# Rotary embedding in a sparse attention: swapped halves of q and k by transfers across partitions in SBUF, in place of two projections

### What is the reference?

```python
def rope(x):                                   # half = 64
    x1, x2 = x[..., :half], x[..., half:]
    return concatenate([x1*cos - x2*sin, x1*sin + x2*cos], -1)
Q, K, V = split(x @ w_qkv.T + b_qkv, 3)
Q, K = rope(Q), rope(K)
iq = x @ w_iq.T + b_iq                          # 4 heads of 64
ik = x @ w_ik.T + b_ik                          # 64
iw = x @ w_iw.T + b_iw                          # 4
index_scores = einsum('bhqk,bqh->bqk', relu(iq . ik), iw)
mask = top_k(index_scores, 32)                  # per query
attn = softmax(where(mask, Q @ K.T / sqrt(128), -inf))
out = attn @ V @ w_o.T + b_o
```

### Which lines change?

The swapped copies of the q and k weights and biases are dropped: the weight tile shrinks from 10 to 8 blocks. Six results are left, in three pairs: iq0 and iq1, ik and q, k and v. TensorE issues the third pair between the turns of the two halves of the probabilities, where the fourth stood. ScalarE evicts k where swapped q and k were evicted, and v where swapped k and v were. Two transfers, issued by SP once q and k are evicted, copy partitions 64-127 of q and k to partitions 0-63 of the swapped buffers and the reverse. Each is 64 partitions of 2 KB, 128 KB. GpSimd writes the cosine product to the qr tile, waits for the transfers, multiplies by the sines and adds in place. The stores of sequence b-4 now follow the transfers of b in SP's order.

```diff
-            for st in steps(sp, B, 0, 4, 2):
-                store_rows(1, st, 0, lambda b, r: X[:, tiles(b), :])
+            def turn_halves(st):
+                b, r = st.item(0), st.slot(0, 2)
+                sp.wait_ge(b_["pje"], 6 * b + 5)
+                after(sp, b_["qr"], b - 1)
+                for lo in (0, P // 2):
+                    hi = P // 2 - lo
+                    sp.dma_start(qk[r][lo:lo + P // 2, 2:4, :], qk[r][hi:hi + P // 2, 0:2, :]).then_inc(b_["turn"][r], 16)
+
+            for st in (Step(s) for s in range(B + 4)):
+                if st.on(0, B):
+                    turn_halves(st)
+                if st.on(4, B):
+                    store_rows(1, st, 4, lambda b, r: X[:, tiles(b), :])
...
-                    pool.wait_ge(b_["pje"], 8 * b + 7)
-                    pool.tensor_tensor(qk[r][:, 0:2, :], qk[r][:, 0:2, :], const("cos").unsqueeze(1).to_broadcast([P, 2, S]),
+                    pool.wait_ge(b_["pje"], 6 * b + 5)
+                    after(pool, b_["S"], C * (b - 1))
+                    pool.tensor_tensor(qr[r][:, :, :], qk[r][:, 0:2, :], const("cos").unsqueeze(1).to_broadcast([P, 2, S]),
                                        ALU.mult).then_inc(b_["rp"], 1)
+                    pool.wait_ge(b_["turn"][r], 32 * (b // 2 + 1))
                     pool.tensor_tensor(qk[r][:, 2:4, :], qk[r][:, 2:4, :], const("sin").unsqueeze(1).to_broadcast([P, 2, S]),
                                        ALU.mult).then_inc(b_["rp"], 1)
                     add_heads(b, r, 0)
                     pool.wait_ge(b_["rp"], 2 * (b + 1))
-                    after(pool, b_["S"], C * (b - 1))
-                    pool.tensor_tensor(qr[r][:, :, :], qk[r][:, 0:2, :], qk[r][:, 2:4, :], ALU.add).then_inc(b_["qr"], 1)
+                    pool.tensor_tensor(qr[r][:, :, :], qr[r][:, :, :], qk[r][:, 2:4, :], ALU.add).then_inc(b_["qr"], 1)
...
-                    after(pe, b_["pje"], 8 * b + 2 * (pair - 1))
+                    after(pe, b_["pje"], 6 * b + 2 * (pair - 1))
                     for i in (2 * pair, 2 * pair + 1):
-                        to = bank[2 + pair % 2][:, i % 2 * S:(i % 2 + 1) * S]
-                        if i < 7:
+                        to = bank[2 + (3 * st.slot(0, 2) + pair) % 2][:, i % 2 * S:(i % 2 + 1) * S]
+                        if i < 5:
...
                     project(0)
                     project(1)
-                    project(2)
...
                     turn_probabilities(b, r, 0)
                 if st.on(0, B):
-                    project(3)
+                    project(2)
...
                 if st.on(0, B):
+                    pe.wait_ge(b_["pje"], 6 * st.item(0) + 3)
                     index_scores(0)
...
-                    projected(2)
+                    projected(2, (0,))
...
-                    projected(3)
-                    act.wait_ge(b_["pj"], 5 * (b + 1))
+                    projected(2, (1,))
+                    act.wait_ge(b_["pj"], 4 * (b + 1))
```

More of the change, by code:

```diff
@@ L139, in build @@
         WR = sb("WR", [P, E])
-        COL = sb("COL", [P, 10])
-        WB = sb("WB", [P, 10 * D])
+        COL = sb("COL", [P, 8])
+        WB = sb("WB", [P, 8 * D])
         WVO = sb("WVO", [P, D])
@@ L270, in build @@
             tails.append({k: sem(f"{n}t_{k}") for k in
-                          ("x", "st", "mv", "ve", "rs", "xf", "T", "xfT", "R", "lg")} | {
+                          ("x", "st", "xf", "T", "xfT", "R", "lg") + (("mv", "ve", "rs") if n == "a" else ())} | {
                           "store": sems(f"{n}t_store", 2), "rest": sem(f"{n}t_rest")})
@@ L282, in build @@
                "idx", "rel", "prt", "hs", "s1", "wk", "v", "pen", "S", "ttr", "exp", "PT", "prT", "PV",
-               "pinv", "xo")} | {"x": sems("b_x", 2)}
+               "pinv", "xo")} | {"x": sems("b_x", 2), "turn": sems("b_turn", 2)}
         def xrows(dram, b, lo, hi):
@@ L589, in route_tensor @@
                     pe.wait_ge(b_["row"], 1)
-                    pe.matmul(bank[3][:, 0:D], bv_rep[:, :], WB[:, 7 * D:8 * D], start=True, stop=True)
-                    pe.matmul(bank[4][:, 0:D], WB[:, 8 * D:9 * D], WB[:, 7 * D:8 * D], start=True, stop=True).then_inc(b_["wvo"], 1)
+                    pe.matmul(bank[3][:, 0:D], bv_rep[:, :], WB[:, 5 * D:6 * D], start=True, stop=True)
+                    pe.matmul(bank[4][:, 0:D], WB[:, 6 * D:7 * D], WB[:, 5 * D:6 * D], start=True, stop=True).then_inc(b_["wvo"], 1)
                 keep_clock(KEEP_ROUTE, bank[2][:, 0:P])
@@ L712, in _ @@
                         mm = pe.matmul(bank[5][:, S + c * IDX_HEADS:S + (c + 1) * IDX_HEADS], xbT[r][:, c * P:(c + 1) * P],
-                                       WB[:, 9 * D:9 * D + IDX_HEADS], start=False, stop=(c == C - 1))
+                                       WB[:, 7 * D:7 * D + IDX_HEADS], start=False, stop=(c == C - 1))
                     mm.then_inc(b_["pj"], 1)
@@ L800, in _ @@
                     xf_out(0, st.item(5), st.slot(5, 2), bank[6][:, 0:S])
-            act.activation(bv_rep[:, :], ones, ACT.Copy, scale=COL[:, 9:10]).then_inc(b_["row"], 1)
+            act.activation(bv_rep[:, :], ones, ACT.Copy, scale=COL[:, 7:8]).then_inc(b_["row"], 1)
             def route_exp(n, k):
@@ L874, in _, with projected @@
                 b, r = st.item(0), st.slot(0, 2)
[L876 to L880, removed]
+                def projected(pair, which=(0, 1)):
+                    act.wait_ge(b_["pj"], 4 * b + pair + 1)
+                    for i in (2 * pair + w for w in which):
+                        src = bank[2 + (3 * r + pair) % 2][:, i % 2 * S:(i % 2 + 1) * S]
                         if i == 3:
-                            after(act, b_["qr"], b - 1)
-                        if i < 7:
-                            dst = iq[r][:, i, :] if i < 2 else ik[r][:, :] if i == 2 else qk[r][:, (0, 2, 1, 3)[i - 3], :]
+                            after(act, b_["rp"], 2 * (b - 1))
+                        if i < 5:
+                            dst = iq[r][:, i, :] if i < 2 else ik[r][:, :] if i == 2 else qk[r][:, i - 3, :]
                             act.activation(dst, src, ACT.Identity, bias=COL[:, 2 + i:3 + i]).then_inc(b_["pje"], 1)
@@ L1348 @@
     wt = a["L0_attn_b_w_qkv"].T
-    other = np.r_[D // 2:D, 0:D // 2]
     wiq, wik = a["L0_attn_b_w_iq"].T, a["L0_attn_b_w_ik"].T
@@ L1352 @@
     wiw[:, :IDX_HEADS] = a["L0_attn_b_w_iw"].T
-    w_idx = np.concatenate([wiq, wik, wik, wt[:, :D], wt[:, :D][:, other], wt[:, D:2 * D], wt[:, D:2 * D][:, other],
-                            a["L0_attn_b_w_o"].T, a["L0_attn_b_w_qkv"][2 * D:], wiw], axis=1)
+    w_idx = np.concatenate([wiq, wik, wik, wt[:, :D], wt[:, D:2 * D], a["L0_attn_b_w_o"].T, a["L0_attn_b_w_qkv"][2 * D:], wiw], axis=1)
     bq, bk, bv = np.split(a["L0_attn_b_b_qkv"], 3)
@@ L1357 @@
     cols = np.stack([a["L0_attn_a_gamma"].reshape(D), a["L0_attn_a_beta"].reshape(D), biq[:D], biq[D:],
-                     np.concatenate([bik, bik]), bq, bq[other], bk, bk[other], bv], axis=1)
+                     np.concatenate([bik, bik]), bq, bk, bv], axis=1)
     w1 = a["L0_ffn_W1"].transpose(1, 0, 2)
```

### What did one profiled run look like?

One profiled execution on the slowest core, in us unless ns is written; L12 is line 12 of the kernel. 1 busy time (PEld: TensorE's weight loads), 2 busy tenths in 40 slices (PEclk: granted clock), 3 DMA queues, 4 the chain that ended last, 5 costly groups with the idle time before them and its releaser, 6 DMA issues. The chain is left out here.

```text
span 620.6 us, 12764 instructions
## 1 busy us (share of the span) xinstructions
PE 461.4 (74%) x3048; PEld 391.5 (63%) x3048; DVE 377.8 (61%) x1502; ACT 336.9 (54%) x935; POOL 286.6 (46%) x329
## 2 busy tenths in 40 slices
PE   1889958511998989699899999989649412998882
PEld 1688848411987878466667667667439312887872
DVE  6789957001455543199899999989956001555552
ACT  1668821201555652588988998998521202565651
POOL 5554421773000002497778788775311772143432
PEclk9989967855899999899999999999758855999998
DMA  8922221342000111001002001100020331000000
GB/s 244 304 58 70 85 69 3 103 108 60 5 27 27 30 31 36 13 13 31 27 27 52 25 25 43 33 27 26 26 35 12 108 102 51 7 31 31 26 27 21
DMA packets 45060, 32.31 MB, mean 52 GB/s; under 512 B 13524, under 2 KB 39508, under 8 KB 45012
## 3 DMA queue, kind: packets, MB, share of 16 engines
q1 hardware_dynamic: 39892, 19.11, 11.0%
q0 software_dynamic: 5120, 12.62, 7.5%
HBM read 19.10 MB, written 12.62 MB: 51 GB/s over the span
## 5 line engine op out<-in xcount | busy, mean ns | idle before, releaser
L832 ACT ACTIVATE w<-WE 128x644 f32 x78 | 57.7, 740 | 139.2 <-DVE big L1185 116.2
L627 PE MATMUL bank<-X,w 128*128 x624 | 92.7, 294 | 42.0 <-issue 22.7
L637 PE MATMUL bank<-WE,hT 128*128 x624 | 87.8, 286 | 35.4 <-issue 29.3
L627 PEld LDWEIGHTS bank<-X,w 128*128 128x128 f32 x624 | 79.9, 200 | 53.8 <-issue 53.1
L1169 DVE TENSOR_SCALAR hT<-bank,w 128x128 f32<-128x128 f32 x156 | 47.6, 347 | 94.9 <-PE bank L627 43.2
L637 PEld LDWEIGHTS bank<-WE,hT 128*128 128x128 f32 x624 | 79.8, 200 | 37.8 <-issue 37.6
L425 POOL DMA_INDIRECT big<-rows,gidx x64 | 60.9, 951 | 46.2 <-DVE gidx L1144 27.3
L445 POOL DMA_INDIRECT X<-x,pidx x32 | 31.6, 988 | 104.3 <-DMA x<-big 96.7
L658 PE MATMUL bank<-xbT,WB 128*128 128x256 f32 x224 | 60.6, 402 | 12.5 <-ACT xbT L869 8.6
L431 POOL DMA_INDIRECT out<-big,gidx x32 | 31.0, 969 | 63.4 <-DVE big L1185 63.4
L844 ACT ACTIVATE hT<-bank,w 128x128 f32<-128x128 f32 x156 | 48.1, 362 | 15.2 <-remote 8.2
(11 more groups left out here) (163 smaller groups left out, 1030.9 us busy)
## 6 DMA issues: line engine op xcount, KB each, us to landing
WE<-w_experts SPq DMA_DIRECT2D x2, 2048.0 KB, 11.3
rows<-xf SPq DMA_DIRECT2D x32, 128.0 KB, 2.2
rows<-X SPq DMA_DIRECT2D x32, 128.0 KB, 2.6
X<-x SPq DMA_DIRECT2D x4, 512.0 KB, 6.5
x<-big SPq DMA_DIRECT2D x32, 64.0 KB, 1.5
big<-rows,gidx POOLq DMA_INDIRECT x64
WB<-w_idx SPq DMA_DIRECT2D x1, 640.0 KB, 5.7
WE<-b SPq DMA_DIRECT2D x1, 512.0 KB, 13.4
```

The lines of the kernel that those rows point to most:

```text
L627: mm = pe.matmul(bank[r + 2 * (k // 2)][:, k % 2 * P:(k % 2 + 1) * P], w1[st.slot(1, 3)][:, k * P:(k + 1) * P], moving, start=True, stop=True)
L637: mm = pe.matmul(bank[4 + r][:, 0:D], hT[r][:, k, :], WE[:, bass.ds(expert[(s - 2) % TURN], 1), W2_AT + k * D:W2_AT + (k + 1) * D].rearran ...
L832: act.activation(w1[st.slot(0, 3)][:, :], WE[:, bass.ds(expert[st.base], 1), 0:W1_LEN].rearrange("p a w -> p (a w)"), ACT.Copy).then_inc(f ...
```

### How long did it take before?

| what | before |
|---|---|
| median of three runs | 623.12 us |
| the profiled execution: its time, its span | 622.51 us, 620.6 us |
| mean granted TensorE clock | 0.888 |
| busy share of the span: PE, DVE, ACT, POOL | 74%, 61%, 54%, 46% |
| 380 to 400 us, in the sparse attention, busy of 20 us: PE, DVE, ACT, POOL | 18.84, 18.11, 17.24, 16.61 us |
| granted clock in 380 to 400 us | 1.00 |
| start of the first projections (PE L658) in two steps running | 379.89 us, 391.79 us |
| projections L658: count, mean | 224 instructions, 402 ns |
| evictions L885 of q, k and their swapped forms: count, mean | 64, 493 ns |

### What was expected?

The prediction took a chain across ScalarE and TensorE, no engine full, to bound the 11.9 us step; 2.8 us for late prT less some 0.5 us from the first two steps gave +2.3 us: 625.4 us, range 619.5 to 632.0.

### Did it help?

The kernel now needs 1.9% more time.

The changed kernel takes 634.76 us, the median of ten runs (630.05 to 641.55), against 623.05 us before (621.26 to 624.87, ten runs). The ratio is 1.0188, with a 95% interval of 1.0155 to 1.0221: slower by 11.7 us. The profiled execution took 634.23 us, with a span of 632.3 us.

A forecast was written before the change was run, and what follows sets the result against it.

The forecast's parts named there:

- GpSimd had idled up to 1.6 us ahead of its head sum: GpSimd before the first head sum: idle up to 1.6 us, so the transfers landing later were counted as nothing.
- the sine product's later start: GpSimd's sine product: transfers land near 400.4 us, 1.2 us after it started before; counted as nothing.
- no engine being full: Sparse attention: no engine is full; a chain crossing ScalarE and TensorE closes a step of 11.9 us.
- the two evictions taken from ScalarE: ScalarE ahead of prT and v: removing 0.44 and 0.47 us only lengthens waits, counted as nothing in full steps.
- k, announced only with v: ScalarE evicts k ahead of prT, which starts 0.2 us late; over fourteen steps 2.8 us more.
- the first two steps give back 0.5 us: First two steps, without probabilities: may give back some 0.5 us together, estimated from 0.9 us of evictions.
- opposite case of 616.8 us: Waits shrink with lighter queues, half of 0.9 us returns in fourteen steps, 6.3 us; chance of faster 0.22.

### Why the prediction missed

**The main cause.** The kernel became 1.9% slower because GpSimd's cosine product moved onto VectorE's normalisation xf, a pair of tensor_scalar instructions in every step. The change lets that product start once k is evicted. k is now evicted ahead of the turned probabilities prT (in one step k at 380.20 us, prT at 380.57 us), so the product stands ready behind the gather that GpSimd issues at 380.96 us; before, it waited for an eviction behind prT, and xf was over by then (xf until 397.53 us, the product from 397.93 us). One instruction of the pair stands still until the product ends: the pair takes up to 2.2 us instead of 0.6 us, seven times in full and twice in part, and once the product held the next instruction, nb, in its place (1.64 instead of 0.15 us). The 26 instructions of xf took 20.5 instead of 7.8 us. A first stall was mostly absorbed (a step of 11.98 us), the second and third in a row made steps of 12.7 and 13.0 us, and behind them came one of 13.5 us at a lower clock. With the cosine product alone held back until v was evicted, the changed kernel took 627.16 instead of 634.76 us, and the ratio to the kernel before fell from 1.0188 to 1.0054. With the cosine product alone moved forward in the kernel before, without transfers, it took 643.41 instead of 623.51 us. Both directions name the same cause; the first kept the transfers and lost the stalls, and the second has the stalls without transfers.

The Trainium skill, page "SBUF — State Buffer", section "Who interferes with whom", states that VectorE and GpSimd share one pair of SBUF ports, that a VectorE instruction in a 2-port mode, which a tensor_scalar can be, contends for it, that one with two SBUF inputs contends with a GpSimd instruction that reads SBUF, and that the loser "fully blocks". The trace agrees on the blocking: in all seven full stalls the held instruction ended 0.09 to 0.10 us after the product did, and two products of 1.28 us held the pair for 3.42 us where one held it for 2.19 us. Which mode xf runs in, no trace shows, and the recorded starts do not tell who wins: each time the held instruction had begun 0.56 to 0.60 us ahead of the product, while the gather ran. By the same section PE and ACT never wait for anyone there; here ScalarE waited all the same, at one remove, 0.51 us for VectorE's late result.

**Step by step.**

- The prediction said that GpSimd had idled up to 1.6 us ahead of its head sum, so that more waiting there costs nothing. This is the step that failed. GpSimd did have that time: it waited 26.2 us for transfers in all, and its waits for ScalarE before the head sums fell from 27.4 to 10.8 us. But the prediction asked only whether GpSimd had time, and not what VectorE does in the slots into which GpSimd's work moves. It priced the sine product's later start and put the cosine product's earlier one at nothing, without a reason; that one cost 8.3 us with what followed from it. It also began from no engine being full, but VectorE was busy 18.11 of 20 us before. By an estimate from this it had 1.1 us to spare in a step of 11.9 us, and one stall takes 1.6 us.
- The prediction said that the two evictions taken from ScalarE stand ahead of waits and return nothing. That was right in the undisturbed steps: ScalarE's wait for the product with v grew to 1.3 to 1.4 us from 0.9 us, and with the cosine product held back a full step took 11.91 us, not less than the 11.82 us of before.
- The prediction said that k, announced only with v, delays prT by 0.2 us a step, 2.8 us in all. The mechanism was right and the size was off by half: with the cosine product held back the undisturbed step is 0.09 us longer, 1.3 us over fourteen steps. k's eviction started 0.03 us after the end of the matmuls of v (393.69 + 0.61 = 394.30, 394.33 us) where the prediction had put 0.12 us, and prT followed 0.38 us later, not 0.44 us. In a kernel with the cosine product held back, two unused matmuls added in each step and k evicted behind prT, seven of thirteen steps came to 11.66 to 11.85 us in the profiled execution, but others were disturbed again, and the median of 623.99 us (ratio 1.0006, 0.999 to 1.0021) did not fall.
- The prediction said that the first two steps give back 0.5 us. They took 21.51 instead of 20.38 us. The granted clock was 0.65 and 0.81 in them, against 0.84 and 1.00 before. With the cosine product held back they took 19.73 us, but the third step then took 15.05 us at a clock of 0.77, against 11.70 us before. The prediction put the clock at nothing, in these steps and in the full ones, where it fell to 0.87 in two steps of 13.5 us, each behind steps with a stalled xf. With the cosine product held back the last twelve full steps all ran at 1.00, and with two unused matmuls added but the collision left there were still two at 0.87: in full steps the clock falls as a consequence of the stalls.
- The range of 619.5 to 632.0 us missed 634.76 us. Its top had room for late transfers, none for two engines that block each other. Its lower end also left out the prediction's own opposite case of 616.8 us.

**What stays open.** The collision with what follows from it is 8.3 of the 11.7 us. The rest, a ratio of 1.0054, is 3.4 us (3.7 us by the medians, 627.16 against 623.51 us). In the profiled execution of that kernel the first three steps took 34.78 instead of 32.08 us, at the lower clock, and the twelve behind them 1.2 us more than before. Two unused matmuls in each step from the third on brought that kernel from 627.16 to 622.13 us (ratio 0.9981, 0.9967 to 0.9994), with a mean granted clock of 0.885 to 0.893 in nine runs against 0.881 to 0.884 in four. The times and the clock of all these runs fit that TensorE's emptier steps cost clock, but where in the kernel is not shown: in the two profiled executions the first three steps differ by only 1.4 us, and the clock was at its lower level equally long there. Why the kernel with the product held back and the matmuls added is even 1.2 us faster than the one before was not taken apart.

### What carries over to other kernels?

An idle engine is not a free slot: before work on GpSimd moves, even earlier, list what VectorE does at that moment, and keep GpSimd's products off VectorE's tensor_scalar and two-input instructions, by the choice of the semaphore that starts them. A quick sign of such a collision is an engine whose program did not change but whose busy time did (VectorE's 377.8 and 392.3 us). When a wait is renumbered because fewer results precede it, check which event it now stands for; here one eviction's difference was worth 8 us. Work taken off ahead of a wait returned nothing here, and two unused matmuls put back on TensorE in each step were worth 4.5 us once the stalls were gone, so price a removal by the wait that follows it.

### What did the runs show of the hardware?

- A tensor_scalar of VectorE waits for a tensor_tensor of GpSimd that is queued behind a gather, even where it starts 0.56 us before that product's recorded start (381.38 against 381.94 us). It ends 0.09 us after the product. The gather alone costs it nothing (0.60 us for the pair).
- An instruction of VectorE with two inputs is held in the same way: 1.64 instead of 0.15 us for one, 1.36 instead of 0.48 us for another.
- Two products in a row are waited out together (3.42 us), with no turn for VectorE between them.
- A moderate stall can cost twice: in two steps behind stalled ones the granted clock averaged 0.87, with 3.4 us at its lower level (1.2 GHz), and the first projections took 3.6 us instead of 2.0 us.
- Two transfers of 128 KB across the partitions of SBUF landed in 3.0 us each (median), against 2.6 us for stores of that size before, and 2.8 us for the same stores in the changed kernel.
